# Products that need only the condition (late shifts, scales, gates, shares, the graph's query product) moved from the attention loop into the feed-forward stages, with a new order of the loop

## The edit

Stage 0 keeps its shift, scale, gate and share in the loop. For stages 1 to 3 these, and the query product of the graph, are computed after the loop: TensorE makes shifts, scales and gates before `shared_first(0)` and the shares and the query product between the steps of stages 0 and 1; ScalarE copies the raw shifts and the share of stage 1, GpSimd adds the biases, VectorE adds the gates' bias out of PSUM and copies the later shares and the query product. Part of the filler goes, and the offsets of the graph's first bank are written in stage 2 and not in stage 1. The order of the steps of the loop is written anew on TensorE, VectorE and ScalarE.

```diff
-        share = sb("share", [GB, 4, 2 * D])
+        share = sb("share", [GB, 2, 2 * D])
+        share_late = sb("share_late", [GB, 3 * D])
@@ GpSimd
-                    for k in range(4):
-                        PS(shift[:, k, :], ada_raw[:, k, 0, :], col(f"shift{k}"), 0.0, ALU.add, ALU.add).then_inc(shift_done, 1)
...
+                    PS(shift[:, 0, :], ada_raw[:, 0, 0, :], col("shift0"), 0.0, ALU.add, ALU.add).then_inc(shift_done, 1)
+                    PS(scale[:, 0, :], ada_raw[:, 0, 1, :], col("scale0"), 1.0, ALU.add, ALU.add).then_inc(scale_done, 1)
...
-                    PT(gates[:, :, :], gates[:, :, :], rows_sb[:, o:o + 4 * D].rearrange("p (k d) -> p k d", k=4), ALU.add).then_inc(gadd_done, 1)
+                    PT(gates[:, 0, :], gates[:, 0, :], row("gb0"), ALU.add).then_inc(gadd_done, 1)
...
+            def late_shifts_scales():
+                at = EARLY_AT["cols"][0] + COL["shift1"]
+                bias = early[:, at:at + 6].rearrange("p (k j) -> p k j", j=2)
+                pool.wait_ge(wu_done, 3)
+                PT(shift[:, 1:4, :], ada_raw[:, 1:4, 0, :], over(bias[:, :, 0], 3, GB), ALU.add).then_inc(shift_done, 1)
+                PT(scale[:, 1:4, :], ada_raw[:, 1:4, 1, :], over(bias[:, :, 1], 3, GB), ALU.add).then_inc(scale_done, 1)
+                pool.wait_ge(scale_done, 2)
+                PS(scale[:, 1:4, :], scale[:, 1:4, :], 1.0, 0.0, ALU.add, ALU.add).then_inc(scale_done, 1)
+            def late_gate_biases():
+                pool.wait_ge(gate_copied, 2)
+                for k in range(1, 4):
+                    PT(gbias[:, k, :], gates[:, k, :], row(f"f2b{k}"), ALU.mult).then_inc(gbias_done, 1)
...
+            tokens_and_bias(0)
+            late_shifts_scales()
+            late_gate_biases()
+            tokens_and_bias(1)
+            offsets()
+            tokens_and_bias(2)
+            tokens_and_bias(3)
@@ ScalarE
-                CP(ada_raw[:, :, :, :].rearrange("p k j b -> p (k j b)"), ADA).then_inc(wu_done, 1)
+                CP(ada_raw[:, 0, :, :].rearrange("p j b -> p (j b)"), ADA[:, 0:2 * GB]).then_inc(wu_done, 1)
-            def copy_qW():
-                act.wait_ge(qw_mm, 1)
-                CP(qW[:, :], own_bank(3, 0)[:, 0:P]).then_inc(qW_done, 1)
-                CP(gates[:, :, :].rearrange("p k d -> p (k d)"), own_bank(3, 1)).then_inc(gate_copied, 1)
+                CP(gates[:, 0, :], own_bank(3, 1)[:, 0:D]).then_inc(gate_copied, 1)
-                CP(share[:, 2 * j:2 * j + 2, :].rearrange("b k h -> b (k h)"), own_bank(4, j)[0:GB, :]).then_inc(share_done, 1)
+                CP(share[:, j, :], own_bank(4, j)[0:GB, 0:HIDDEN[j]]).then_inc(share_done, 1)
...
             affine(7, 2)
-            affine(7, 3)
             exponent(6)
             gelu_table()
+            affine(7, 3)
             hidden(0)
+            copy_aT(6)
             hidden(1)
-            copy_aT(6)
@@ ScalarE, stage k, between the reciprocal deviation and the Gelu table; behind the Gelus
+                if k == 0:
+                    act.wait_ge(wu_mm, 2)
+                    CP(ada_raw[:, 1:4, :, :].rearrange("p k j b -> p (k j b)"), ADA[:, 2 * GB:8 * GB]).then_inc(wu_done, 1)
...
+                if k == 0:
+                    act.wait_ge(share_mm, 2)
+                    CP(share[:, 1, :], graph_bank(0)[0:GB, 0:HIDDEN[1]]).then_inc(share_done, 1)
@@ VectorE, stage k, behind the scaled tokens
                 if k == 0:
+                    dve.wait_ge(gate_mm, 2)
+                    dve.wait_ge(d_rows, 16)
+                    o = ROW["gb1"][0]
+                    V.tensor_tensor(gates[:, 1:4, :], S0[:, 0:3 * D].rearrange("p (k d) -> p k d", k=3),
+                                    rows_sb[:, o:o + 3 * D].rearrange("p (k d) -> p k d", k=3), ALU.add).then_inc(gate_copied, 1)
                     dve.wait_ge(adj_done, 2)
                     V.tensor_reduce(cond[:, :], adjf[:, :].rearrange("p (k l) -> p k l", l=L), AX.X, ALU.add).then_inc(cond_done, 1)
-                    V.tensor_reduce(vb[:, :], adjw[:, :].rearrange("p (k l) -> p k l", l=L), AX.X, ALU.add).then_inc(vb_done, 1)
+                if k == 1:
                     dve.wait_ge(cond_done, 1)
                     V.tensor_scalar(amask[:, :], cond[:, :], 0.0, None, ALU.is_gt).then_inc(amask_done, 1)
+                    dve.wait_ge(share_mm, 3)
+                    V.tensor_copy(share_late[:, :], graph_bank(1)[0:GB, 0:3 * D]).then_inc(share_done, 1)
+                    V.tensor_reduce(vb[:, :], adjw[:, :].rearrange("p (k l) -> p k l", l=L), AX.X, ALU.add).then_inc(vb_done, 1)
+                if k == 2:
+                    dve.wait_ge(qw_mm, 1)
+                    V.tensor_copy(qW[:, :], S0[:, 0:D]).then_inc(qW_done, 1)
@@ TensorE, helpers
             def shifts_and_scales():
                 pe.wait_ge(hT_done, 2)
-                for k in range(4):
-                    shift_scale(k)
+                shift_scale(0)
-            def query_product():
-                own_free(3, 0)
-                pe.wait_ge(d_mid, 16)
-                pe.wait_ge(expand_done, 2)
-                M(own_bank(3, 0)[:, 0:P], cond_tok[:, :, :].rearrange("p b t -> p (b t)"), mid("wsq"), start=True, stop=True).then_inc(qw_mm, 1)
-                M(own_bank(3, 1), silu_tok[:, :, :].rearrange("p b t -> p (b t)"), mid_sb[:, o:o + 4 * D], start=True, stop=True).then_inc(gate_mm, 1)
+                M(own_bank(3, 1)[:, 0:D], silu_tok[:, :, :].rearrange("p b t -> p (b t)"), mid_sb[:, o:o + D], start=True, stop=True).then_inc(gate_mm, 1)
-                pe.wait_ge(shift_done, 4)
-                for k in (2 * j, 2 * j + 1):
...
+                pe.wait_ge(shift_done, 1)
+                M(own_bank(i, j)[0:GB, 0:HIDDEN[0]], shift[:, 0, :], mid("f1w0"), start=True, stop=True).then_inc(share_mm, 1)
@@ TensorE, loop: one stretch of the new order (groups 5 to 7)
             queries_keys(6, 0)
+            folded_values(3)
+            weights_T(3)
+            scores(4)
+            own_probs(5, 0)
+            own_probs(5, 1)
+            logits(3)
+            transpose_h(7)
+            heads_T(5, 0)
+            heads_T(5, 1)
+            folded_values(4)
             queries_keys(6, 1)
-            weights_T(3)
-            own_probs(5, 0)
-            scores(4)
-            folded_values(3)
-            own_probs(5, 1)
-            heads_T(5, 0)
             queries_keys(6, 2)
-            heads_T(5, 1)
-            transpose_h(7)
-            logits(3)
...
@@ TensorE, behind the loop
+            def late_shift_scale():
+                pe.wait_ge(wgt_done, 1)
+                for k in range(1, 4):
+                    last = shift_scale(k)
+                last.then_inc(wu_mm, 1)
+            def late_gate_products():
+                o = MID["gate1"][0]
+                M(S0[:, 0:3 * D], silu_tok[:, :, :].rearrange("p b t -> p (b t)"), mid_sb[:, o:o + 3 * D], start=True, stop=True).then_inc(gate_mm, 1)
+            def late_share(k):
+                if k == 1:
+                    pe.wait_ge(shift_done, 2)
+                    M(graph_bank(0)[0:GB, 0:HIDDEN[1]], shift[:, 1, :], mid("f1w1"), start=True, stop=True).then_inc(share_mm, 1)
+                if k == 2:
+                    M(graph_bank(1)[0:GB, 0:D], shift[:, 2, :], mid("f1w2"), start=True, stop=True)
+                if k == 3:
+                    M(graph_bank(1)[0:GB, D:3 * D], shift[:, 3, :], mid("f1w3"), start=True, stop=True).then_inc(share_mm, 1)
+            def late_query_product():
+                pe.wait_ge(gate_copied, 2)
+                M(S0[:, 0:D], cond_tok[:, :, :].rearrange("p b t -> p (b t)"), mid("wsq"), start=True, stop=True).then_inc(qw_mm, 1)
...
-            stay_busy(S0, 2)
+            late_shift_scale()
+            late_gate_products()
             shared_first(0)
...
-                stay_busy(bank((k + 1) % 2), 1, P)
+                if k == 0:
+                    late_share(1)
+                elif k == 1:
+                    late_query_product()
+                else:
+                    stay_busy(bank((k + 1) % 2), 1, P)
                 need(pe, f_resm, k)
...
-                if k == 1:
+                if k == 0:
+                    late_share(2)
+                    late_share(3)
+                    stay_busy(bank(0), 1, P)
+                if k == 2:
                     graph_offsets(0)
-                if k == 2:
                     graph_offsets(1)
...
                 if k < 3:
-                    stay_busy(bank(k % 2), 1)
+                    stay_busy(bank(k % 2), 1, 2 * P if k == 0 else CH)
                 stay_busy(bank(k % 2), 1, 3 * P if k == 1 else 2 * P)
```

More of the change, by code:

```diff
@@ L416, in gate_sums @@
                     pool.wait_ge(f2b_done, 1)
-                    for k in range(4):
-                        PT(gbias[:, k, :], gates[:, k, :], row(f"f2b{k}"), ALU.mult).then_inc(gbias_done, 1)
+                    PT(gbias[:, 0, :], gates[:, 0, :], row("f2b0"), ALU.mult).then_inc(gbias_done, 1)
             def ordered_table():
```

(239 more changed lines are left out.)

178 lines of the change are left out of this document (81 added, 97 removed).

## The computation

```python
# L0: attention with q/k layer norms, then expert choice feed-forward
shift = silu(t) @ W_ada.T + b_ada
h = _ln(x, ln1_g, ln1_b) + shift
qkv = (h @ Wqkv.T).reshape(b, n, 3, H, HD)          # H = 16 heads of HD = 64
q, k = _ln(q, qn_g, qn_b), _ln(k, kn_g, kn_b)        # per head
attn = softmax(einsum('bhnd,bhmd->bhnm', q, k) / sqrt(HD))
x = x + o @ Wout.T
gate = softmax(tok @ Wgate.T)                        # tok: all 1024 tokens, E = 8
vals, idx = top_k(gate.T, bs // E)                   # 128 tokens of each expert
y = gelu(_ln(tok[idx]) @ fc1s + b1s) @ fc2s + b2s
tok = tok.at[idx_flat].add(y * w)
# L1, L2: four feed-forward stages, k = 0..3 (hidden width 256, 256, 128, 256)
emb = silu(t) @ ada_w + ada_b                        # shift, scale, gate: of the sequence alone
y = gelu((layernorm(x) * (1 + scale) + shift) @ w1 + b1) @ w2 + b2
x = x + gate * y                                     # stage 0 also masked by row
# L3: graph attention over the first 20 tokens of each sequence
self_feat = concat([v, q_exp]) @ W_self.T + b_self   # q_exp: condition, 0 where the row of v sums to 0
aff = where(adj.sum(-1) > 0, qh . kh / sqrt(dh), NEG) + (adj @ w_bias + b_bias)
out = softmax(aff) @ kv, then Wout, for both directions
return v + relu(self_feat + out_0 + bout_0 + out_1 + bout_1)
```

## The kernel as it stood

| | |
|---|---|
| time before, median of 2 runs | 144.03 us (143.92 to 144.13) |
| profiled execution: time | 144.13 us |
| its span on the slowest core | 142.3 us (all cores 139.8 to 142.3 us) |
| PE busy | 134.1 us (94%), 1964 instructions |
| weight loads (PEld) busy | 98.2 us (69%) |
| DVE busy | 110.7 us (78%), 257 instructions |
| ACT busy | 111.2 us (78%), 250 instructions |
| POOL busy | 35.3 us (25%), 61 instructions |
| chain that ended last | PE 70%, ACT 12%, DVE 6%, DMA 5%, issue 4% |

### Profiler output for the unedited kernel

How to read it: one execution, slowest core, us unless ns; L and a number is a source line. 1 busy time by engine, 2 the same in 40 slices (tenths; PEclk the granted TensorE clock), 3 DMA queues, 4 the chain that set the end, 5 groups by cost and what they waited for, 6 DMA issues and landing times.

```text
span 142.3 us, 4950 instructions; the slowest of 8 cores (139.8 to 142.3 us)
## 1 busy us (share of the span) xinstructions
PE 134.1 (94%) x1964; PEld 98.2 (69%) x1964; DVE 110.7 (78%) x257; ACT 111.2 (78%) x250; POOL 35.3 (25%) x61
## 2 busy tenths in 40 slices
PE   6699999999999999999999999999999999899981
PEld 5565856976466665657757697988999556568741
DVE  0777999767989997998999998978998653243684
ACT  3345779578999898899999988999996587866270
POOL 8820030020081044188187202200000131010000
PEclk9999999599999999999999999999999999999999
DMA  4999996850800630700800000000000000000000
GB/s 123 186 298 333 326 358 192 302 208 7 295 5 0 159 145 0 295 5 2 290 18 0 0 5 5 5 0 5 5 0 5 5 0 0 0 0 0 5 0 23
DMA packets 4063, 12.84 MB, mean 90 GB/s; under 512 B 708, under 2 KB 1352, under 8 KB 3784
## 3 DMA queue, kind: packets, MB, share of 16 engines
q1 hardware_dynamic: 3896, 12.39, 27.0%
q10 hardware_dynamic: 144, 0.13, 0.3%
HBM read 12.45 MB, written 0.07 MB: 88 GB/s over the span
## 4 chain that ended last, share of the span: by engine, by line
PE 70%; ACT 12%; DVE 6%; DMA 5%; issue 4%; SPq 1%; ACTq 0%; DVEq 0%
PE PS_ALL L1334 17%; PE PS_ALL L1356 10%; PE PS_ALL L1327 6%; PE PS_ALL L1366 6%; DMA fc<-in_wqk 5%; PE PS_ALL L1598 4%; ACT kT L533 2%; PE PS_ALL L1390 2%; PE PS_ALL L1582 2%; ACT hid L555 2%; PE PS_ALL L1798 2%; ACT L558 2%; PE PS_ALL L1379 2%; PE PS_ALL L1793 1%; DVE ss L862 1%
## 5 line engine op out<-in xcount | busy, mean ns | idle before, releaser
L1334 PE MATMUL PS_ALL<-wqk,hT 128*128 128x512 f32 x64 | 32.4, 608 | 0.1
L862 DVE TENSOR_REDUCE ss<-sq 128x8 f32<-128x512 f32 x32 | 21.3, 679 | 2.1 <-ACT sq L505 1.9
L870 DVE TENSOR_TENSOR qkn<-PS_ALL,rstd 128x512 f32<-128x512 f32 x32 | 21.3, 676 | 1.0 <-ACT rstd L517 0.8
L505 ACT ACTIVATE sq<-PS_ALL 128x512 f32<-128x512 f32 x32 | 18.7, 593 | 4.4 <-PE PS_ALL L1334 3.4
L1356 PEld LDWEIGHTS PS_ALL<-early,qkn 128*128 128x128 f32 x128 | 15.3, 146 | 8.4 <-issue 5.8
L1356 PE MATMUL PS_ALL<-early,qkn 128*128 128x128 f32 x128 | 19.5, 285 | 0.1
L533 ACT ACTIVATE kT<-PS_ALL,early 64x512 f32<-64x512 f32 x24 | 18.1, 771 | 0.5 <-PE PS_ALL L1356 0.4
L525 ACT ACTIVATE qT<-PS_ALL,early 128x512 f32<-128x512 f32 x16 | 12.2, 774 | 2.9 <-PE PS_ALL L1356 2.9
L362 POOL TENSOR_TENSOR smx<-smx,rden 128x512 f32<-128x512 f32 x6 | 6.3, 1048 | 30.5 <-DVE rden L908 30.5
L1327 PE MATMUL PS_ALL<-fc,early 128*128 128x256 f32 (+3 forms) x40 | 13.5, 440 | 0.0
L1334 PEld LDWEIGHTS PS_ALL<-wqk,hT 128*128 128x128 f32 x64 | 10.2, 190 | 4.5 <-issue 3.8
(11 more groups left out here) (210 smaller groups left out, 261.2 us busy)
## 6 DMA issues: line engine op xcount, KB each, us to landing
fc<-in_fc SPq DMA_DIRECT2D x8, 512.0 KB, 4.4
mid_sb<-in_mid SPq DMA_DIRECT2D x1, 1666.0 KB, 17.1
rows_sb<-in_rows SPq DMA_DIRECT2D x1, 1286.0 KB, 21.6
fc<-in_wqk SPq DMA_DIRECT2D x4, 256.0 KB, 6.0
mid_sb<-in_ada SPq DMA_DIRECT2D x1, 512.0 KB, 8.5
wout_nat<-in_wout_nat SPq DMA_DIRECT2D x1, 512.0 KB, 9.3
wv_nat<-in_wv_nat SPq DMA_DIRECT2D x1, 512.0 KB, 11.5
wv<-in_wv SPq DMA_DIRECT2D x1, 512.0 KB, 12.0
```

Of the source, the lines that this page charges most:

```text
L505: AC(sq[:, c % 2, :], qk_bank(c), ACT.Square).then_inc(sq_done, 1)
L862: V.tensor_reduce(ss[:, 8 * c:8 * (c + 1)], sq[:, c % 2, :].rearrange("p (h d) -> p h d", d=HD), AX.X, ALU.add).then_inc(ss_done, 1)
L870: V.tensor_tensor(heads(qkn[:, cs]), heads(qk_bank(c)), over(rstd[:, 8 * c:8 * (c + 1)], 8, HD), ALU.mult).then_inc(qkn_done, 1)
L1334: M(qk_bank(c), hT[:, P * g:P * (g + 1)], wqk[:, CH * c:CH * (c + 1)], start=True, stop=True).then_inc(qk_mm, 1)
```

## Timing with the edit

New time over old: 0.984, so faster.

The changed kernel takes 142.05 us (median of 11 runs, 140.63 to 142.36) against 144.13 us (10 runs): ratio 0.984, 95% interval 0.9797 to 0.9884. Now and then an execution falls in a slower state (146.41 and 147.75 us of the kernel before); every ratio here is taken over the fast ones and so isn't quite the quotient of the medians. The profiled execution is one of 142.2 us, its slowest core 7 spans 140.4 us.

A forecast was written before the change was run, and what follows sets the result against it. TensorE was taken to bound the kernel between about 30 and 87 us. From 144.0 us, a loop gain of 2.8 us and a stage charge of 0.3 us gave 141.5 us, range 139.6 to 144.0.

The forecast's parts named there:

- the 3.6 us of the passes: Loop and its start: TensorE passes taken out, 2.3 us between 30 and 87 us and 1.3 us earlier, at most.
- The loop's gain: Whole loop: of at most 3.6 us of passes taken out of TensorE, 2.8 us comes through.
- a discount for waits for VectorE: Loop, 40 to 50 us: VectorE is busy 9.85 of ten us, so part of the freed TensorE time becomes waits.
- The passes at 15 us: Between 15.5 and 17.3 us: twelve of sixteen small shift and scale passes go, about 0.11 us each, 1.3 us.
- the doubt that the order and not the passes may set the pace there: At 15 us: the order may set the pace, one reason why not all of the 3.6 us comes through.
- The new order, counted as neutral: Loop: the new order of steps neither gains nor loses, give or take 1 us.
- The stages, charged 0.3 us: Feed-forward stages: taking the work back in costs 0.2 us before the first and 0.1 us after its second product.
- The late shifts and gates against the filler: Before the first stage: shifts of 1.3 us and gates of 0.64 us replace 1.72 us of filler, 0.2 us later.
- the queue behind that product: After the first stage's second product: 2.4 us of TensorE work against tokens there after 2.2 us, costing 0.1 us.
- The offset groups: Feed-forward stages: the groups move from one gap to another, which cancels.
- The way to the other side: VectorE paces the loop, 0.5 us gained; stages delayed, new wait of 2.4 us: 147.4 us; slower by over 2%: chance 0.04.
- The late work: Feed-forward stages, in the strongest case for a slower kernel: it delays three stages by 0.5 us each.

## Review

### Why the prediction was right in size and wrong in its reasons

**Main cause.** The change gains because two halves that each lose time gain together: over the whole runs the kernel takes 144.85 us with the new order alone, 146.77 with the moved work alone and 142.05 with both, against 144.1 before. On a core without a lower clock or a late start the new order alone brought the experts' last pass 1.3 us later than before, the moved work alone 0.3 us earlier, and both together 2.6 us earlier. Once the list is the new one, taking the work out is worth 3.9 us there (109.3 to 105.4), about the 3.6 us of the passes and some more; with the old list it is worth 0.3. Where the passes went shows in TensorE's idle time from the loop's gate product to the experts' last pass: with the old list it rose from 0.8 to 2.0 us when they were taken out, with the new list it stayed at about 1 us (1.05 and 0.88). With the new list the chain of waits lies on TensorE nearly throughout, and the time of the passes came out in full; with the old one it runs through ScalarE for 10 us between 85 and 98 us. The late work then costs 1.1 us ahead of and in the feed-forward stages. The ratio of the whole change is 0.984.

**The loop's gain, forecast 2.8 us, measured 2.6.** The number was right, the step under it wrong. The prediction read the chain of waits of the old kernel, 30 to 87 us, as proof that TensorE bounded the loop, "so a pass taken out of it is worth its own length", with a discount for waits for VectorE. With the work moved and the old order kept, 3.6 us of passes out gave 0.3 us. From 50 to 70 us TensorE's idle time grew from 0.15 to 1.4 us, and the chain, which had run from share product to share product, ran for 8.4 us through VectorE's maximum, normalization and denominator and ScalarE's queries and keys. Behind 87 us, where the prediction said nothing, the old chain was ScalarE's already. The chain names only the last releaser. A second chain, through VectorE and ScalarE, lay just behind, and the products had been put where TensorE would have waited for it.

**The passes at 15 us, counted at 1.3 us.** These are the small shift and scale products of the later stages. With the old order they were worth nothing: the first scores of the attention began at 24.1 us with them and at 24.2 without, and TensorE had 0.80 us of idle time from 15 to 20 us in their place. In the new order, putting them back moved the first scores from 20.8 to 21.7 us and the end by 0.9 us on that core, the median by 1.4 us. The prediction named the doubt that the order and not the passes may set the pace there, and gave it, together with the waits for VectorE, 0.8 us in all; with the old order it was worth the whole 1.3.

**The new order, counted as neutral.** This was the step that failed most. Without the move it was 1.2 to 1.3 us slower than the old one on that core (median 144.85 us, ratio 1.0039, 1.0006 to 1.0072). With the move it was 2.3 us faster than the old one (first shared product at 107.6 us against 109.9). The two effects are not terms that can be summed. The Trainium skill, "TensorE: Matmul & The Clock Gate", section "Architectural detail: the array is 16× 32×32, not 1× 128×128", says that ScalarE and VectorE take their instructions strictly first in, first out, and that TensorE's queue can pull weight loads ahead of matmuls in flight. The moved work alone agrees with that: twelve passes taken out left 0.80 us of idle time in their place, and no later step of the list filled it.

**The stages, charged 0.3 us, cost 1.1.** The late shifts and gates against the filler cost the 0.2 us that was forecast (experts' last pass to first shared product: 2.2 us against 2.0). The other 0.9 us lie between the transpositions that open the stages: first to second 5.38 us instead of 4.61, second to third 4.48 instead of 5.02, third to fourth 5.24 instead of 4.57. In the first gap 0.2 us is the second stage's share, which stands ahead of the first stage's second product and was not in the sum; the rest is the queue behind that product, put at 2.4 us from the columns of its passes. It took 2.86, against a wait of 2.2 us for the normalized tokens: its filler of 128 columns alone took 0.42 us, where the kernel before shows 0.22 for the same. The offset groups were said to cancel. Taken out of the second gap they gave back 0.5 us, put into the third, whose queue was already longer than its wait, they cost 0.7. Cutting filler of 128 and 256 columns in the first gap and 512 in the third gained 1.0 us (142.05 to 141.01 us), and no late copy or sum of another engine was then on the chain in the first gap.

**The rest of the 2.1 us.** The core read above gained 1.4 to 1.5 us, the measured medians differ by 2.1. Over all executions the best tenth of the cores went from 140.0 to 138.5 us, the median core from 140.9 to 138.9 and the slowest from 142.2 to 140.2: the 0.5 us on top comes from cores that lag less behind the best. In the profile before the laggards were a core with a lower clock at 24 to 28 us and one with a wait of 1.5 us that nothing in the profile explains. Why the changed kernel has fewer of them is open.

**The way to the other side.** The prediction's strongest rival had VectorE set the loop's pace, so that only 0.5 us is gained there. The moved work alone with the old order comes near it (0.3 us), but the engine was more often ScalarE: of 30 to 87 us the chain then lay on ScalarE for 5.2 us and on VectorE for 2.5, before for 0.8 and 0. That another engine stands close behind TensorE was right, and it was given too small a place. The late work did not delay three stages by 0.5 us each; it cost 1.1 us in all.

### What to carry to other kernels

A chain of waits that runs through one engine without gaps does not show that shorter work there shortens the kernel: extra work may sit where a wait would be, as it did here. Judge a removal together with a new order of all engines, and test the two halves apart: each can lose where both gain. Where moved work goes into a gap that filler already fills, measure the new queue against the wait and cut the filler to it; counted by columns it came out at 2.4 us and took 2.86, and 1.0 us lay in filler that had become too long.

### What the runs showed of the hardware

A core's TensorE clock can fall to its half level, 1.2 of 2.4 GHz, while the trace shows TensorE as busy throughout: with the twelve passes computed twice, core 0 was granted 0.50 from 110 to 112 us and 0.69 from 112 to 114 us, and core 2 of the same execution 1.00 throughout. Ahead of the fall TensorE had run the last experts' products, the small late passes, the gates and the first stage's short products. From the first shared product of the first stage to the last of the second, core 0 took 6.3 us and core 2 4.7. That execution lost 1.5 us by it on each of two cores and nothing on the other six, and the profile of the kernel with less filler, which gives TensorE less work in the same stages, shows no such fall on any of its eight cores. What sets it off is open. One profile of the slowest core mixes it with what the program does.
